# Graph-convolution scores on one core: the bias term as a row of R^T, and R^T on 125 partitions

## The edit

The three zero partitions of R^T go: a pair of R^T is loaded as 125 partitions (`RT[0:IC]`). The users' bias term leaves Q. It becomes a 126th row: `X` gets `gcn_b` as an extra column, so that Z has it as row 125, and row 125 of R^T (chunk 0 only) takes deg x d_u, which TensorE turns from columns into rows, VectorE copies out of PSUM, and ScalarE's queue writes into `RT` in four small transfers. `users_own` then turns `duEW` itself; for the first four pairs this stands ahead of `propagate`, for the others at the group's start. `spread`, `XN`, `bS` and `Q` go. Pair 6 is stored whole, by one transfer in place of three.

```diff
-    STRIPES, STEP = P // ONE, IC // 4
+    STRIPES = P // ONE
     FIRST, LATE = 2, TILES - 3
     GROUPS = [(0,), (1,), (2, 3), (4, 5), (6,), (7,)]
+    ROW_PAIRS = (6, 2)
...
-            sp.dma_start(spread[:, :], item_places).then_inc(s_spread, 16)
             for j in range(PAIRS):
-                sp.dma_start(RT[:, j, :, :, :], ratings_T[j]).then_inc(s_RT[j], 16)
-
-            for j in range(PAIRS - 2):
+                sp.dma_start(RT[0:IC, j, :, :, :], ratings_T[j]).then_inc(s_RT[j], 16)
+
+            for j in range(PAIRS - 1):
                 for s in range(2):
                     sp.wait_ge(s_Y[s], 2 * j + 2)
                 sp.dma_start(Y_dram[:, 2 * j:2 * j + 2, :],
                              Y[:, 2 * j * ITEMS:(2 * j + 2) * ITEMS]).then_inc(s_stored, 16)
-            for j in (PAIRS - 2, PAIRS - 1):
-                first, middle = 2 * j * ITEMS, 2 * j * ITEMS + HALF
-                for s in range(2):
-                    sp.wait_ge(s_Y[s], 2 * j + 1)
-                    at = first + 3 * HALF * s
-                    sp.dma_start(Y_rows[:, at:at + HALF], Y[:, at:at + HALF]).then_inc(s_stored, 16)
-                if j < PAIRS - 1:
-                    for s in range(2):
-                        sp.wait_ge(s_Y[s], 2 * j + 2)
-                    sp.dma_start(Y_rows[:, middle:middle + ITEMS], Y[:, middle:middle + ITEMS]).then_inc(s_stored, 16)
+            first, middle = 2 * (PAIRS - 1) * ITEMS, 2 * (PAIRS - 1) * ITEMS + HALF
+            for s in range(2):
+                sp.wait_ge(s_Y[s], 2 * PAIRS - 1)
+                at = first + 3 * HALF * s
+                sp.dma_start(Y_rows[:, at:at + HALF], Y[:, at:at + HALF]).then_inc(s_stored, 16)
             sp.wait_ge(s_Y[1], 2 * PAIRS)
             sp.dma_start(Y_rows[:, middle + HALF:middle + ITEMS],
                          Y[:, middle + HALF:middle + ITEMS]).then_inc(s_stored, 16)
-            sp.wait_ge(s_stored, 16 * (PAIRS + 5))
+            sp.wait_ge(s_stored, 16 * (PAIRS + 3))
...
+            def placed(n):
+
+                k, first = ROW_PAIRS[n], sum(ROW_PAIRS[:n])
+                act.wait_ge(s_rows, n + 1)
+                for s in range(2):
+                    nc.scalar.dma_start(RT[IC:IC + 1, first:first + k, 0, s, :],
+                                        rows[n][k * s:k * s + k, :]).then_inc(s_placed[n], 16)
+
+            placed(0)
...
+            placed(1)
...
             def degrees_scaled(n):
 
-                tiles = slice(8 * n, 8 * n + 8)
-                pool.wait_ge(s_du, 4 * n + 4)
-                nc.gpsimd.tensor_tensor(sdeg[:, tiles], rdeg[:, tiles], du[:, tiles], ALU.mult).then_inc(s_sdeg, 1)
-
-            def biased(n, first, k):
-
-                tiles = slice(first, first + k)
-                nc.gpsimd.tensor_tensor(bS[:, tiles, :], gb_row.unsqueeze(1).to_broadcast([P, k, H]),
-                                        sdeg[:, tiles].unsqueeze(2).to_broadcast([P, k, H]),
-                                        ALU.mult).then_inc(s_bS, 1)
-                pool.wait_ge(s_bS, n + 1)
-                nc.gpsimd.tensor_tensor(Q[:, tiles, :], bS[:, tiles, :], duEW[:, tiles, :],
-                                        ALU.add).then_inc(s_Q, 1)
-
-            for j in range(4):
+                k, first = ROW_PAIRS[n], sum(ROW_PAIRS[:n])
+                tiles = slice(2 * first, 2 * first + 2 * k)
+                pool.wait_ge(s_du, first + k)
+                nc.gpsimd.tensor_tensor(sdeg[n][:, :, :], rdeg[:, tiles].rearrange("p (j s) -> p s j", s=2),
+                                        du[:, tiles].rearrange("p (j s) -> p s j", s=2), ALU.mult).then_inc(s_sdeg, 1)
+
+            for j in range(ROW_PAIRS[0]):
                 inverse_roots(j)
                 scaled(j)
             degrees_scaled(0)
-            for j in range(4, PAIRS - 1):
+            for j in range(ROW_PAIRS[0], PAIRS - 1):
                 inverse_roots(j)
                 scaled(j)
             inverse_roots(PAIRS - 1)
             pool.wait_ge(s_cdeg, 1)
             nc.gpsimd.tensor_tensor(di[:, :], cdeg[:, :], half_neg[:, 0:CH], ALU.pow).then_inc(s_di, 1)
-            pool.wait_ge(s_small, 16)
-            pool.wait_ge(s_sdeg, 1)
-            pool.wait_ge(s_duEW, PAIRS - 1)
-            biased(0, 0, 4)
-            biased(1, 4, 4)
             degrees_scaled(1)
-            pool.wait_ge(s_sdeg, 2)
-            pool.wait_ge(s_duEW_last, 1)
-            biased(2, 8, 8)
...
+            nc.vector.tensor_copy(X[:, :, IC], gb.to_broadcast([P, CH // 2])).then_inc(s_gb, 1)
...
-            items = PB[B_X][:, 0:HALF]
-            nc.vector.tensor_scalar(XT[:, :].rearrange("p (c a r) -> p c a r", a=STRIPES, r=ONE),
-                                    bass.AP(items.tensor, items.offset,
-                                            [list(items.ap[0]), [IC, CH // 2], [STEP, STRIPES], [1, ONE]]),
+            nc.vector.tensor_scalar(X[:, :, 0:IC], PB[B_X][:, 0:HALF].rearrange("p (c i) -> p c i", i=IC),
                                     FW[:, H:H + 1], None, ALU.add).then_inc(s_X, 1)
             for t in range(6, LATE):
                 added(t)
 
+            def rows_out(n):
+                k = ROW_PAIRS[n]
+                dve.wait_ge(s_rows_mm, n + 1)
+                nc.vector.tensor_copy(rows[n][:, :], PB[B_X][0:2 * k, 0:P]).then_inc(s_rows, 1)
+
+            rows_out(0)
...
-            nc.vector.tensor_tensor(Z[:, :, :].rearrange("p (b c) h -> p c b h", b=2),
-                                    PB[B_XT][:, 0:CH * H].rearrange("p (c b h) -> p c b h", b=2, h=H),
-                                    di[:, :].rearrange("p (b c) -> p c b", b=2).unsqueeze(3)
-                                    .to_broadcast([P, CH // 2, 2, H]), ALU.mult).then_inc(s_Z, 1)
+            nc.vector.tensor_tensor(Z[0:IC + 1, :, :].rearrange("p (b c) h -> p c b h", b=2),
+                                    PB[B_XT][0:IC + 1, 0:CH * H].rearrange("p (c b h) -> p c b h", b=2, h=H),
+                                    di[0:IC + 1, :].rearrange("p (b c) -> p c b", b=2).unsqueeze(3)
+                                    .to_broadcast([IC + 1, CH // 2, 2, H]), ALU.mult).then_inc(s_Z, 1)
...
+            rows_out(1)
...
             def users_own(j):
 
-                pe.wait_ge(s_Q, 1 if j < 2 else 2 if j < 4 else 3)
-                last = nc.tensor.matmul(PB[B_U[group_of[j] % 2]][:, column_of(j):column_of(j) + P],
-                                 Q[:, 2 * j:2 * j + 2, :].rearrange("p s h -> p (s h)"), ident,
-                                 start=False, stop=True, is_transpose=True, skip_group_check=True)
-                return last
+                if j < PAIRS - 1:
+                    pe.wait_ge(s_duEW, j + 1)
+                else:
+                    pe.wait_ge(s_duEW_last, 1)
+                nc.tensor.matmul(PB[B_U[group_of[j] % 2]][:, column_of(j):column_of(j) + P],
+                                 duEW[:, 2 * j:2 * j + 2, :].rearrange("p s h -> p (s h)"), ident,
+                                 start=(j < 2), stop=False, is_transpose=True, skip_group_check=True)
+
+            def degrees_by_user(n):
+
+                pe.wait_ge(s_sdeg, n + 1)
+                if n > 0:
+                    pe.wait_ge(s_rows, n)
+                k = ROW_PAIRS[n]
+                nc.tensor.transpose(PB[B_X][0:2 * k, 0:P], sdeg[n][:, :, :].rearrange("p s j -> p (s j)"),
+                                    ident).then_inc(s_rows_mm, 1)
 
             def propagate(g):
                 pairs = GROUPS[g]
@@ -441,14 +446,18 @@
                 if g >= 2:
                     pe.wait_ge(s_U, g - 1)
                 for j in pairs:
+                    if j >= 4:
+                        users_own(j)
                     pe.wait_ge(s_RT[j], 16)
-                for c in range(CH):
+                for c in (1, 2, 3, 4, 5, 0):
+                    height = IC
+                    if c == 0:
+                        height = IC + 1
+                        pe.wait_ge(s_placed[0 if first < ROW_PAIRS[0] else 1], 32)
                     for s in range(2):
-                        nc.tensor.matmul(bank[H * s:H * s + H, at:at + k * P], Z[:, c, :],
-                                         RT[:, first:first + k, c, s, :],
-                                         start=(g < 2 and c == 0), stop=False, skip_group_check=True)
-                for j in pairs:
-                    last = users_own(j)
+                        last = nc.tensor.matmul(bank[H * s:H * s + H, at:at + k * P], Z[0:height, c, :],
+                                                RT[0:height, first:first + k, c, s, :],
+                                                start=False, stop=(c == 0), skip_group_check=True)
                 last.then_inc(s_U_mm, 1)
...
             features_by_item()
+            users_own(0)
+            users_own(1)
             aggregate(3)
+            users_own(2)
+            users_own(3)
             aggregate(4)
             column_sums_of_tile(TILES - 3)
```

(73 more changed lines are left out.)

## What the kernel has to compute

```python
d_u = clip(1.0 + R.sum(axis=1), 1e-08) ** (-0.5)
d_i = clip(1.0 + R.sum(axis=0), 1e-08) ** (-0.5)
item_feats = item_feature_matrix @ feat_w + feat_b
fu = d_u[:, None] * user_emb
fi = d_i[:, None] * item_feats
support_u = d_u[:, None] * (fu + R @ fi)
support_i = d_i[:, None] * (fi + R.T @ fu)
user_out = support_u @ gcn_w + gcn_b
item_out = support_i @ gcn_w + gcn_b
return user_out @ item_out.T
```

## The kernel as it stood

| what | value |
|---|---|
| median of the runs | 58.56 us (58.54 to 58.57) |
| the profiled execution's own time | 58.07 us |
| its span in the profile | 55.9 us |
| TensorE matmul (PE) busy | 47.2 us, 85% |
| ScalarE (ACT) busy | 28.0 us, 50% |
| VectorE (DVE) busy | 26.5 us, 48% |
| GpSimd (POOL) busy | 17.4 us, 31% |
| moved by the DMA engines | 19.84 MB, mean 355 GB/s |
| chain that ended last: PE / DMA / SyncE's issues | 55% / 16% / 11% |

### Profiler output for the unedited kernel

The page is one execution under the profiler, slowest core; times in us unless marked ns, Lnnn a source line. Parts: engine busy times, 40 slices in busy tenths (PEclk is TensorE's granted clock), DMA queues, the critical chain, the costliest instruction groups (busy, mean ns, idle before and its releaser), DMA issues.

```text
span 55.9 us, 1014 instructions
## 1 busy us (share of the span) xinstructions
PE 47.2 (85%) x371; PEld 25.8 (46%) x371; DVE 26.5 (48%) x41; ACT 28.0 (50%) x57; POOL 17.4 (31%) x37
## 2 busy tenths in 40 slices
PE   3999996988939799999999999999999999990000
PEld 3223693442312334548785565646565757640000
DVE  0000048898999892324993700890069148075000
ACT  4409339666999999500053602880269157174000
POOL 2000422837187668699999000000000000000000
PEclk9999999999999999999999999999999999999996
DMA  0799999999999999999999999999952995989950
GB/s 0 142 395 373 395 390 403 406 406 410 393 402 406 395 411 426 430 405 418 431 427 427 428 413 421 413 400 425 417 211 95 412 412 218 391 302 377 368 205 6
DMA packets 6052, 19.84 MB, mean 355 GB/s; under 512 B 800, under 2 KB 1696, under 8 KB 6048
## 3 DMA queue, kind: packets, MB, share of 16 engines
q1 hardware_dynamic: 5904, 19.59, 88.9%
q10 hardware_dynamic: 144, 0.19, 0.9%
HBM read 13.64 MB, written 6.14 MB: 354 GB/s over the span
## 4 chain that ended last, share of the span: by engine, by line
PE 55%; DMA 16%; SPq 11%; DVE 3%; issue 3%; POOL 2%; ACT 0%; POOLq 0%
PE PB L447 20%; PE PB L466 18%; DMA R<-ratings 16%; PE PB L382 10%; SPq L130 7%; DVE Y L352 3%; PE PB L432 3%; PE PB L391 3%; POOL du L237 1%; PE PB L424 1%; SPq L141 1%; SPq L138 1%; SPq L135 1%; SPq L134 1%; POOL duEW L243 1%
## 5 line engine op out<-in xcount | busy, mean ns | idle before, releaser
L179 ACT ACTIVATE Y<-R 128x750 f32<-128x750 f32 x16 | 13.3, 829 | 5.9 <-DMA R<-ratings 5.5
L352 DVE TENSOR_SCALAR Y<-PB,du 128x375 f32<-128x375 f32 x16 | 9.7, 609 | 11.7 <-PE PB L466 11.5
L382 PE MATMUL PB<-R,duEW 128*64 128x375 f32 x64 | 11.6, 489 | 2.2 <-POOL duEW L243 2.2
L447 PE MATMUL PB<-RT,Z 128*64 128x128 f32 (+1 forms) x144 | 11.7, 312 | 0.0
L196 ACT ACTIVATE Y<-PB,du 128x375 f32<-128x375 f32 x16 | 9.2, 574 | 3.2 <-PE PB L466 2.6
L447 PEld LDWEIGHTS PB<-RT,Z 128*64 128x64 f32 x144 | 8.5, 137 | 3.7 <-issue 2.1
L190 ACT COPY U<-PB 128x128 f32<-128x128 f32 (+1 forms) x6 | 1.8, 302 | 13.2 <-PE PB L432 13.2
L292 DVE TENSOR_TENSOR PB<-PB,R 128x750 f32<-128x750 f32 x8 | 7.6, 945 | 0.6
L382 PEld LDWEIGHTS PB<-R,duEW 128*64 128x64 f32 x64 | 4.0, 135 | 7.8 <-POOL duEW L243 4.4
L466 PE MATMUL PB<-Vo,U 64*128 64x375 f32 x32 | 6.8, 501 | 0.0
L466 PE MATMUL PB<-Vs,U 64*128 64x375 f32 x32 | 6.5, 482 | 0.0
(11 more groups left out here) (42 smaller groups left out, 28.9 us busy)
## 6 DMA issues: line engine op xcount, KB each, us to landing
RT<-ratings_T SPq DMA_DIRECT2D x8, 768.0 KB, 17.0
R<-ratings SPq DMA_DIRECT2D x16, 375.0 KB, 8.0
scores<-Y SPq DMA_DIRECT2D x6, 750.0 KB, 4.5
scores<-Y SPq DMA_DIRECT2D x5, 187.5 KB, 3.2
FT<-item_feat_T SPq DMA_DIRECT2D x1, 375.0 KB, 7.1
scores<-Y SPq DMA_DIRECT2D x1, 375.0 KB, 2.9
WET<-weights_emb_T SPq DMA_DIRECT2D x1, 320.0 KB, 4.4
WET<-weights_emb_T SPq DMA_DIRECT2D x1, 256.0 KB, 4.6
```

The lines of the kernel that those rows point to most:

```text
L179: nc.scalar.activation(Y[:, t % 8 * ITEMS:(t % 8 + 1) * ITEMS], R[:, t, :], ACT.Identity, accum_out=rsum[:, t:t + 1]).then_inc(s_rsum, 1)
L352: nc.vector.tensor_scalar(scores_out(j, x, 1), PB[SLOTS[n % 3][1]][:, 0:HALF], du[:, 2 * j + 1:2 * j + 2], None, ALU.mult).then_inc(s_Y[1], 1)
L382: last = nc.tensor.matmul(PB[B_G][H * b:H * b + H, 0:HALF], duEW[:, t, :], R[:, t, b * HALF:(b + 1) * HALF], start=(t == 0), stop=(t == TI ...
L447: nc.tensor.matmul(bank[H * s:H * s + H, at:at + k * P], Z[:, c, :], RT[:, first:first + k, c, s, :], start=(g < 2 and c == 0), stop=False ...
```

## On the chip

New time over old: 1.474, so slower.

The changed kernel takes 85.47 us (median of 11 runs, 85.21 to 85.94) against 58.32 us for the kernel before (10 runs): a ratio of 1.474, 95% interval 1.468 to 1.480. The span of the profiled execution grew from 55.9 to 83.5 us.

The account below looks back on a forecast made before the run. TensorE and the DMA engines were taken as bounds; with R^T on five engines, 0.84 + 1.23 MB each at 26 GB/s take 80 us, start and last landing make the span near 83, plus 2.7 to the median: 84 us, range 75 to 92.

Parts of the forecast that it names:

- Five engines instead of sixteen: Loads of R^T: transfers split into equal shares, so 125 rows go to 5 DMA engines with 25 rows each, not 16.
- The size: DMA: 2.07 MB on each of five engines at 26 GB/s take 80 us; span near 83, median about 84 us.
- TensorE waits for R^T, and the saved transposes and the row for gb vanish in that wait: Second half: eight loads of 5.9 us each hold TensorE, hiding transposes saved (0.26 + 0.26 + 0.37 us) and gb's row.
- The price of the rest: TensorE's chain, first three groups: if rows still spread over 16 engines, 0.89 us of transposes stays saved, giving 57.6 us.
- The case for the other side: R^T rows spread over 16 engines after all; 0.89 us stays saved, time 57.6 us; no chance of its own given.
- Two short ACT transfers: Row for gb, written by two short transfers on ACT's queue: claimed to vanish in TensorE's wait for R^T.
- The merged store of pair 6: Stores: the saving from merging was claimed to vanish in TensorE's wait for R^T; no size of its own given.

## Review

### Why the prediction was right on the time, and where a step missed

The forecast was 84 us (75 to 92) and the measured time is 85.47 us, against 58.32 us before. The main cause of the 27 us is that the loads of R^T have 125 rows, which five of the sixteen DMA engines carry alone: with R^T loaded as 128 rows and all else as changed (the row for the bias gb written to another tile, so that the scores lack that term), the kernel took 59.44 us. Conversely, the old kernel with nothing altered but its R^T transfers, cut into 125 and 3 rows, took 90.06 us.

- **Five engines instead of sixteen: right.** The prediction argued from the packet count of the old page that each transfer goes out in equal shares with one closing packet per engine, and that 125 rows allow 5 shares. The new trace shows 130 packets for each load of R^T, 125 + 5, a DMA share of 0.32 and 133 GB/s. Other cuts bear it out: 3 rows had 3 closing packets and 29 rows one, with stretches of 26 to 28 GB/s. The Trainium skill, "DMA: Bandwidth & Descriptors", section "Why a DMA increments its semaphore by 16 and not by 1", states the rule: the largest number up to 16 that divides the slowest dimension of both sides. The packet counts of the runs agree for 128, 125, 112, 96, 29, 16, 13 and 3 rows.
- **The size: near, with small errors on both sides.** 2.07 MB on each of five engines at 26 GB/s were to take 80 us, and the span to be near 83 us, perhaps 2 us less if lone engines ran faster; it is 83.5 us. The engines ran at 26.6 GB/s while R^T came in on five of them, but at 24 GB/s each (387 / 16) in the 17 us before, with all sixteen in use, so nothing was gained on the whole. From the span to the median 2.7 us were added, read across two executions; within one it is 2.2 us before (58.07 - 55.9) and 2.0 us after (85.53 - 83.5). The last R^T lands at 67.95 us, and the stores keep the five engines busy after the compute engines have stopped.
- **TensorE waits for R^T, and the saved transposes and the row for gb vanish in that wait: right.** It waited 19.1 us, and 1.3 us for the row. Its clock fell as well: in the window from 43 to 50 us, after about seven idle microseconds, the granted clock was 0.50, the 1.2 GHz level, and a group of 24 matmuls took 5.39 us that takes 2.81 us at the upper level, as it did with R^T loaded as 128 rows. This did not set the end: TensorE waited for R^T again after it, and the last two groups ran at 1.00.
- **The price of the rest: the step that failed.** The case for the other side held that without the loss in the transfers the 0.89 us of transposes taken off TensorE's chain would stay saved and give 57.6 us. At the full rate the kernel took 59.44 us, 1.9% more than before (0.9 to 2.9%), not less. The savings are there: of the transposes priced at 0.89 us none is left on the chain in the first three groups. But the first group of propagation ended 1.87 us later than before (29.80 against 27.93 us): 0.53 us were a wait for the row of gb, whose small write took 4.84 us to land behind the loads, and 1.36 us a later start, behind a last tile of R that landed later, whose cause no run isolated. From there to the last eviction the kernel made up 0.41 us only, as 0.20 us for turning the degrees into a row had joined the chain. "Two short ACT transfers", as the prediction had it, were four, and the first two of them stand on the chain once nothing longer hides them.
- The merged store of pair 6 was not tried alone. With 128 rows the kernel ends 4.7 us after its last eviction, against 4.8 us before, so it shows no effect at the end.

### What to carry to other kernels

Before a partition count is trimmed, ask how many equal shares it allows: three zero rows more (2.4% more bytes) were worth 26 us here. Count the packets of a queue in the profile; rows and closing packets give the number of engines of each transfer, and a DMA share that is a plain fraction of 16 at full rate per engine says the same. Repairing an odd count with a second, short transfer is not free: give the rows back or pad to 128, and place a small added row where its landing, 5 to 8 us among bulk loads here, is not awaited.

### What the runs showed that was not expected

Sixteen busy engines can move little more than half. With each pair of R^T loaded by two transfers, of 112 and 13 rows, in the changed kernel the R^T stretch ran at about 240 GB/s, and with 112 and 16 rows in the old kernel at 251, in both at a DMA share above 1.0; with one 128-row transfer it was 421. With 96 and 29 rows one engine carried the 29, and the fifteen others, with shares of 6 rows alone, were just as busy at some 14 to 15 GB/s each, where an engine moved about 26 with 128 rows; so shares of 6 rows are slow without a short transfer on their engines. An extra 16-row transfer behind each 128-row one gave 309. Cutting R^T so that every engine still has eight rows of a pair made the old kernel 13.6% slower.

One explanation fits the extra transfer; it is argued, not shown. The Trainium skill, "SBUF — State Buffer", section "Door 1: The DMA port swizzle (why `[64,N]` ≈ `[32,N]`)", has 16 neighbouring partitions reach only 4 of 16 ports, for an asymptote near 109 GB/s. An estimate from that page: 98 KB at 109 GB/s take 0.90 us, on top of 1.87 us for 786 KB at the measured 421, and 885 KB in 2.77 us are 319 GB/s. The trace has 309, near it. It does not account for the rest: 786 KB at 251 GB/s, with 112 and 16 rows, are 3.13 us, and less 0.90 us for the 16 rows the 112 rows would have gone at 308 GB/s, where with 128 rows it was 421 (an estimate too). No run here separates the ports from another cost of short transfers, and why shares of 6 or 7 rows are slow stays open.

A row write of 3 KB took 4.84 us to land among loads at 424 GB/s and 8.07 us among loads at 240, with 112 + 13 rows. The chain of that kernel (start us, us, what) shows it ahead of the first group's end:

```profile
24.65 8.07 DMA RT<-rows
32.72 0.04 issue
32.76 0.44 PE PB L459 x4
```
